# Two pre-norm decoder layers with routed experts: routing moved into the attention batches, x through a ring, the shared expert as slot tiles

### Which function is being tuned?

```python
x = x + attn0(layernorm(x))     # 16 heads of 16, causal, ALiBi
x = x + ffn0(layernorm(x))      # 16 experts (256->128->256), top 2, plus a shared expert
x = x + attn1(layernorm(x))     # 16 heads of 16, causal
x = x + ffn1(layernorm(x))      # 32 experts (256->96->256), top 8 cut at 0.8 cumulative weight

def ffn0(x):                    # ffn1 alike, without the shared expert
    probs = softmax(x @ Wr.T + bias)
    topk_val, topk_idx = top_k(probs, 2)
    w = topk_val / (sum(topk_val) + 1e-9)
    y[e] = (silu(x @ Wg[e]) * (x @ Wu[e])) @ Wd[e]
    return sum_k w[k] * y[topk_idx[k]] + (silu(x @ sWg) * (x @ sWu)) @ sWd
```

### Which lines change?

The routing stage is gone as a stage of its own. Its steps for the tokens of batch b-1 and b-2 are put between the steps of attention batch b, on the same engines and the same two PSUM work banks; the last two batches' routing comes behind the last attention batch. The loop over the inner six batches is written out. x no longer stays in SBUF: batches are loaded into a ring of four and stored to DRAM when their attention is done, and the combine stage loads and stores them again. The shared expert becomes 32 more tiles at the head of layer 0's slot stage, whose results are scattered like the others, and so one more addend in the combine. The expert weights are loaded and split inside the slot stages of both layers, one expert at each of the first steps, all on ACT and DVE.

```diff
--- before.py
+++ after.py
...
+def work_jobs(NG):
+    both = (0, 1)
+    jobs = [("rows", 0)] + [("qkv", 0, t) for t in range(TG)] + [("stack", G, u) for G in (0, 1) for u in (0, 1)]
+    for b in range(NG):
+        for grp in range(H // 4):
+            G = b * (H // 4) + grp
+            if G + 2 < NG * (H // 4):
+                jobs += [("stack", G + 2, 0), ("stack", G + 2, 1)]
+            jobs += [("max", G)]
+            if grp == 0 and b >= 2:
+                jobs += [("logits", b - 2)]
+            if grp == 1 and b < NG - 1:
+                jobs += [("rows", b + 1)] + [("qkv", b + 1, t) for t in range(TG)]
+            if grp == 1 and b >= 2:
+                jobs += [("counts", b - 2)]
+            if grp == 1 and b >= 1:
+                jobs += [("ctx", b - 1, 0), ("ctx", b - 1, 1)]
+            if grp == 2 and b >= 1:
+                jobs += [("ctxT", b - 1), ("proj", b - 1)]
+            if grp == 3 and b >= 1 and b < NG - 1:
+                jobs += [("routed", b - 1)]
+    jobs += [("routed", NG - 2), ("ctx", NG - 1, 0), ("ctx", NG - 1, 1), ("logits", NG - 2), ("ctxT", NG - 1),
+             ("proj", NG - 1), ("counts", NG - 2), ("routed", NG - 1), ("logits", NG - 1), ("counts", NG - 1)]
+    return [(job, {"logits": (0,), "counts": (1,)}.get(job[0], both)) for job in jobs]
+def jobs_before(NG):
...
+        def over_batches(part):
+            for b in range(NG):
+                part(b, b == 0, b == NG - 1)
...
+            def load_x(b):
+                sp.dma_start(x_of(b), x_from[b].rearrange("(t p) d -> p t d", p=P)).then_inc(x_loaded[b % XRING], 16)
+            load_x(0)
...
+            for b in range(1, XRING):
+                load_x(b)
...
+            for r in range(NG):
+                sp.wait_ge(sem["xr_ready"], r + 1)
+                sp.dma_start(x_to[r].rearrange("(t p) d -> p t d", p=P), x_of(r)).then_inc(x_stored[r % XRING], 16)
+                if r + XRING < NG:
+                    sp.wait_ge(x_stored[r % XRING], 16 * (r // XRING + 1))
+                    load_x(r + XRING)
+                if SHARED:
+                    sp.wait_ge(sem["places_ready"], r + 1)
+                    first = keep.SHARED_AT + r * TG
+                    sp.dma_start(keep.xs[first:first + TG].rearrange("n p d -> p n d"),
+                                 xr[:, r % RRING]).then_inc(shared_stored[r % RRING], 16)
+            sp.wait_ge(sem["ends_ready"], 1)
+            for e in range(E):
+                first = sp.value_load(end_u[0:1, e:e + 1], min_val=0, max_val=E * STRIDE - P)
+                sp.dma_start(keep.xs_flat[bass.ds(first, P)], empty[:]).then_inc(sem["padded"], 16)
+            sp.wait_ge(sem["padded"], 16 * (E + 1))
+            for r in range(XRING):
+                sp.wait_ge(x_stored[r], 16 * (NG // XRING))
+            if SHARED:
+                for r in range(RRING):
+                    sp.wait_ge(shared_stored[r], 16 * (NG // RRING))
...
+            def power_r(r):
+                pool.wait_ge(sem["var_r_ready"], r + 1)
+                pool.tensor_tensor(rstd_r[:], mean_var_r[:, :, 1], const.minus_half[:, 0:TG],
+                                   ALU.pow).then_inc(sem["rstd_r_ready"], 1)
+            def scatter(r, part, parts):
+                pool.wait_ge(sem["places_ready"], r + 1)
+                for c in range(part * COLS // parts, (part + 1) * COLS // parts):
+                    col = r * COLS + c
+                    pool.indirect_dma_start(keep.xs_flat, bass.IndirectOffsetOnAxis(keep.place_u[:, col:col + 1], 0),
+                                            xr[:, r % RRING, c // K, :], None).then_inc(scattered[r % RRING], 16)
             power(0)
             add_bias(0)
...
                     if grp == 1 and not last:
                         add_bias(b + 1)
+                    if grp == 3 and not first:
+                        power_r(b - 1)
                     if not (last and grp >= 1):
                         complete_stacks(G + 3, (grp + 3) % GROUPS)
-            over_batches(pool, batch)
+                    r = b - 2 if grp >= 2 else b - 3
+                    if r >= 0:
+                        scatter(r, (grp + 2) % GROUPS, GROUPS)
+            over_batches(batch)
+            for part in (2, 3):
+                scatter(NG - 3, part, GROUPS)
+            power_r(NG - 1)
+            for r in (NG - 2, NG - 1):
+                scatter(r, 0, 1)
+            for r in (NG - 2, NG - 1):
+                pool.wait_ge(scattered[r % RRING], scatters_of(r))
         @block.scalar
...
+                        if grp == 0 and i == 5 and b >= 2:
+                            exps(b - 2)
...
+                        if grp == 3 and i == 8 and not first and not last:
+                            transposed_hi(("routed", b - 1), sem["rT_hi_ready"])
...
+            def row_stats_r(r):
+                dve.drain()
+                for t in range(TG):
+                    dve.bn_stats(stats6_r[:, t, :], x_rows(r, t))
+                dve.drain()
...
+            def normalise_r(r, t):
+                if t == 0:
+                    if r >= RRING:
+                        dve.wait_ge(scattered[r % RRING], scatters_of(r - RRING))
+                        if SHARED:
...
+            def shift_logits(r):
+                dve.wait_ge(work_ready[0], ready(0, "logits", r))
+                raw = psum[:, WORK, 0:TG * E].rearrange("p (t e) -> p t e", t=TG)
+                if router_bias is not None:
+                    ins = dve.tensor_tensor(logits[:], raw, bias_r[:].unsqueeze(1).to_broadcast([P, TG, E]), ALU.add)
+                else:
+                    ins = dve.tensor_copy(logits[:], raw)
+                ins.then_inc(work_read[0], 1)
+                dve.drain()
+                dve.tensor_reduce(row[:], logits[:], X, ALU.max)
+                dve.drain()
+                dve.tensor_tensor(logits[:], logits[:], per_row(row[:]),
...
+            def choose(r):
+                dve.wait_ge(sem["exps_ready"], r + 1)
+                dve.tensor_reduce(row[:], probs_r[:], X, ALU.add)
+                dve.drain()
+                dve.reciprocal(row[:], row[:])
...
+            def mark_choices(r):
+                dve.tensor_tensor(choices[:], const.iota[:, 0:E].unsqueeze(1).unsqueeze(1).to_broadcast([P, TG, K, E]),
+                                  top_if[:, :, 0:K].unsqueeze(3).to_broadcast([P, TG, K, E]), ALU.is_equal)
...
+            def find_places(r):
+                dve.wait_ge(work_ready[1], ready(1, "counts", r))
+                dve.tensor_tensor(places[:], psum[:, WORK + 1, 0:TG * E].rearrange("p (t e) -> p t e", t=TG),
...
+                    if grp == 3 and not first:
+                        row_stats_r(b - 1)
...
+                        if grp == 0 and b >= 2:
+                            if i == 4:
+                                shift_logits(b - 2)
+                            if i == 7:
+                                choose(b - 2)
+                            if i == 8:
+                                mark_choices(b - 2)
...
+                        if grp == 1 and b >= 2 and i == 7:
+                            find_places(b - 2)
...
+                        if grp == 3 and not first and i in (1, 2, 3, 4):
+                            normalise_r(b - 1, i - 1)
...
+                    if grp == 3 and not first and not last:
+                        transposed_lo(sem["rT_hi_ready"], (b - 1) * DC)
+            over_batches(batch)
+            transposed_lo(sem["rT_hi_ready"], (NG - 2) * DC)
             for half in range(2):
-                norm_contexts(tail_number(("ctx", half)), half)
+                norm_contexts(NG - 1, half)
+            shift_logits(NG - 2)
             transposed_lo(cT_hi_ready, (NG - 1) * DC)
-            add_projection(NG - 1, tail_number(("proj",)))
+            choose(NG - 2)
+            mark_choices(NG - 2)
+            add_projection(NG - 1)
+            row_stats_r(NG - 1)
+            find_places(NG - 2)
+            for t in range(TG):
+                normalise_r(NG - 1, t)
+            transposed_lo(sem["rT_hi_ready"], (NG - 1) * DC)
+            shift_logits(NG - 1)
+            choose(NG - 1)
+            mark_choices(NG - 1)
+            find_places(NG - 1)
+            slot_tables()
...
+            def route_rows(r):
+                pe.wait_ge(sem["xr_ready"], r + 1)
+                transpose_rows(xr[:, r % RRING], "routed", r)
+            def route_logits(r):
+                bank_free(0, "logits", r)
+                bank_free(1, "logits", r)
+                for t in range(TG):
+                    tok = slice(t * P, (t + 1) * P)
+                    for c in range(DC):
+                        ins = product3(pe, psum[:, WORK, t * E:(t + 1) * E], xT_hi[:, c, tok], xT_lo[:, c, tok],
+                                       wr_hi[:, c, :], wr_lo[:, c, :], c == 0, c == DC - 1)
+                ins.then_inc(work_ready[0], 1)
+            def count_choices(r):
```

(149 more changed lines are left out.)

865 lines of the change are left out of this document (287 added, 578 removed).

### Where does the old version spend its time?

The page is one execution under the profiler, slowest core; times in us unless marked ns, Lnnn a source line. Parts: engine busy times, 40 slices in busy tenths (PEclk is TensorE's granted clock), DMA queues, the critical chain, the costliest instruction groups (busy, mean ns, idle before and its releaser), DMA issues. The chain is left out here.

```text
span 2461.6 us, 50893 instructions
## 1 busy us (share of the span) xinstructions
PE 1732.0 (70%) x14956; PEld 1370.5 (56%) x14956; DVE 1420.4 (58%) x4208; ACT 1119.0 (45%) x2769; POOL 992.4 (40%) x1768
## 2 busy tenths in 40 slices
PE   4899988988567495388998898843210189999900
PEld 3566666665566494256666666533210179999900
DVE  3555556554565475466666656465340187777778
ACT  1655665556233273156566555600000177777700
POOL 4322232221044364423223222027777566666610
PEclk9998999999666697689999999955555599999955
DMA  3000000000122464200000000072233246666578
GB/s 106 1 1 0 0 0 0 0 0 1 35 93 96 139 186 162 91 1 1 0 0 0 0 0 0 1 267 101 104 134 143 84 148 189 184 192 190 174 305 324
DMA packets 123544, 212.63 MB, mean 86 GB/s; under 512 B 19856, under 2 KB 87184, under 8 KB 123408
## 3 DMA queue, kind: packets, MB, share of 16 engines
q1 hardware_dynamic: 93456, 127.83, 16.3%
q0 software_dynamic: 29952, 83.01, 9.2%
HBM read 112.65 MB, written 98.12 MB: 86 GB/s over the span
## 5 line engine op out<-in xcount | busy, mean ns | idle before, releaser
L351 ACT ACTIVATE attn_probs<-psum 128x512 f32<-128x512 f32 x640 | 353.8, 600 | 273.1 <-PE psum L622 271.3
L1344 POOL DMA_INDIRECT slot_results<-moe_slots_y,moe_slots_to_row x336 | 329.6, 981 | 199.8 <-issue 114.5
L426 DVE TENSOR_REDUCE attn_neg_max<-psum 128x1 f32<-128x512 f32 (+2 forms) x768 | 355.5, 507 | 35.5 <-PE psum L602 6.4
L882 POOL DMA_INDIRECT slot_rows<-moe_route_xn,moe_keep_place_u x288 | 284.9, 989 | 179.2 <-DVE moe_keep_place_u L1059 94.6
L261 POOL TENSOR_TENSOR attn_q_stack<-attn_q_stack,all_ones 128x64 f32<-128x64 f32 x256 | 75.1, 293 | 641.9 <-ACT attn_k_stack L305 641.9
L622 PE MATMUL psum<-attn_qT,attn_kT 52*128 52x512 f32 (+3 forms) x1024 | 306.9, 369 | 0.0
L602 PE MATMUL psum<-attn_kT,attn_qT 50*128 50x512 f32 (+3 forms) x1024 | 293.2, 381 | 0.0
L421 DVE TENSOR_REDUCE attn_neg_max<-psum 128x2 f32<-128x512 f32 x128 | 87.9, 687 | 310.7 <-PE psum L602 310.6
L1498 PE MATMUL psum<-all_ident,moe_slots_xg 128*128 128x128 f32 x672 | 133.0, 280 | 150.5 <-DMA moe_slots_xg<-slot_rows 144.3
L583 PE MATMUL psum<-all_mask_rows,all_mask_sel 64*128 64x128 bf16 (+2 forms) x1280 | 182.1, 236 | 56.1 <-DVE attn_neg_max L426 53.6
L583 PE MATMUL psum<-all_mask_rowsT,all_mask_sel 64*128 64x128 bf16 (+2 forms) x1280 | 198.0, 236 | 26.1 <-ACT attn_qT L346 22.2
(11 more groups left out here) (230 smaller groups left out, 4917.5 us busy)
## 6 DMA issues: line engine op xcount, KB each, us to landing
moe_slots_xg<-slot_rows SPq DMA_DIRECT2D x336, 132.0 KB
moe_combine_yk<-slot_results SPq DMA_DIRECT2D x72, 512.0 KB, 9.5
moe_keep_w_raw<-w_experts SPq DMA_DIRECT2D x8, 1280.0 KB, 16.7
slot_rows<-moe_route_empty SPq DMA_DIRECT2D x50, 132.0 KB, 1.7
moe_route_w_raw<-w_experts SPq DMA_DIRECT2D x17, 384.0 KB, 3.2
slot_results<-moe_slots_y,moe_slots_to_row POOLq DMA_INDIRECT x336, 2.4
slot_rows<-moe_route_xn,moe_keep_place_u POOLq DMA_INDIRECT x288, 2.4
x_spill<-all_x SPq DMA_DIRECT2D x8, 512.0 KB, 5.7
```

The lines of the kernel that those rows point to most:

```text
L351: act.activation(probs[:, grp % 2, i, :], psum[:, PROBB + n % 3, :], ACT.Exp, scale=float(HD) ** -0.5).then_inc(probs_ready, 1)
L426: ins = dve.tensor_reduce(neg_max[:, t, head:head + 1], bank[:, col:col + w], X, ALU.max, negate=True)
L882: pool.indirect_dma_start(keep.xs_flat, bass.IndirectOffsetOnAxis(keep.place_u[:, c:c + 1], 0), xn[:, g % RING, t, :], None).then_inc(scat ...
L1344: pool.indirect_dma_start(keep.ys[0:NS * P + K * NT * P], bass.IndirectOffsetOnAxis(to_row[:, n:n + 1], 0), y[:, n % YRING, :], None).then ...
```

### How long did it take before?

| | us |
|---|---|
| median of 3 runs | 2468.78 (2463.81 to 2471.03) |
| the profiled execution's own time | 2464.07 |
| its span in the profile | 2461.6 |
| PE busy (matmul) | 1732.0 (70%) |
| PE weight load | 1370.5 (56%) |
| DVE busy | 1420.4 (58%) |
| ACT busy | 1119.0 (45%) |
| POOL busy | 992.4 (40%) |

### What did the forecast say?

The prediction took the two routing stages as leaving TensorE idle, GpSimd's scatters pacing layer 1's, and attention as PE-bound. Its terms, -153 -234 +140 -10 +54 +35 +33 = -135, gave about 2330 us, range 2230 to 2420.

### Faster or slower?

Change in run time: -4.0%.

| | before | after |
|---|---|---|
| median, us | 2469.91 (4 runs, 2463.81 to 2471.17) | 2368.26 (4 runs, 2364.94 to 2377.63) |
| ratio | | 0.9597, 95% interval 0.9568 to 0.9627 |
| span of the profiled execution, us | 2461.6 | 2364.8 |

What follows compares the result with a forecast made beforehand.

Steps and rivals of the forecast that it cites:

- routing no longer stands between attention and the slots: Between attention and the slots: 153 us go in layer 0 and 234 us in layer 1, a tail staying behind attention.
- the growth of attention: Attention, both layers: inserted routing adds 10 us a batch, 140 us for 14 batches, less some 10 us for the loops.
- The 32 tiles of the shared expert: Layer 0's slot stage: 32 more tiles at 1.7 us each add 54 us.
- the waits for weights: Slot stages: waits for expert weights add 20 us in layer 0 and 15 in layer 1, both estimates.
- Layer 0's combine: Combine of layer 0: moving 21 MB takes 66 us at 316 GB/s, about 33 us more than before.
- The written-out loop: Attention batches: writing out the loops takes off some 10 us.
- The strongest way to lose: Attention: stalled engines and held-back head stacks cost 30 us a batch, 420 us, time about 2610 us; chance of slower 0.06.

### Why was the prediction right in direction and size, and where it was off?

The forecast was 2330 us in a range of 2230 to 2420; 2368.26 us were measured. The main cause of the gain is the one forecast: routing no longer stands between attention and the slots. The time from the last exponential of attention to the first slot tile fell from 220.0 to 71.3 us in layer 0 and from 360.9 to 120.1 in layer 1, 390 us in all; 387 were forecast. Before, TensorE was busy for 79 of those 361 us while GpSimd issued scatters one behind the other; now 197 of the 288 scatters run under the attention batches, which hardly feel them: with the scatters as the only routing work left in the batches, these took 69.4 us in layer 0 and 71.1 in layer 1, against 69.4 without any.

The term that was mis-sized is the growth of attention: 10 us a batch, "4 to 5 of PE work and the rest in waits for DVE", 140 us, less 10 for the loop. Measured are 185 us, and a full batch went from 71.1 to 85.3 us in layer 0 and from 70.7 to 88.7 in layer 1. The split was wrong too. TensorE's busy time in a full batch grew by 11.9 and 13.6 us in layers 0 and 1, where 4 to 5 were forecast, and its idle time by 2.4 and 4.4, where 5 to 6 were. The forecast priced the steps at the clock that attention had, 0.97 to 0.98, and did not ask whether it would hold. It did not: full batches ran at 0.86 and 0.84, which is 24 and 28 us of a batch at half clock where it had been 4 and 3. Batches of one kernel with the same instructions show the price: 83.66 us with 20.5 us at half clock and 86.99 us with 27.3. In the kernel after, such pairs give 0.4 to 0.5 us for each us at half clock. So the clock makes about 8 to 10 of the 14 us in layer 0 and 10 to 13 of the 18 in layer 1 (an estimate from these pairs; in the edited kernels the pairs scatter more, from under 0.1 to 0.6). By this estimate the rest, 4 to 8 us, is less than the 10 us forecast: what the sum lacked is the price of the clock, not of the steps.

Which steps do it was then asked on the chip. With TensorE's routing steps kept and VectorE's left out a batch took 80 us at a clock of about 0.91; with VectorE's kept and most narrow matmuls left out, 82 and 85 us at about 0.88; with both, 85 and 89 us. So both engines' steps appear to share in it, by one execution of each. Moving them within the batch returned nothing: with the places found later the wait that had stood out went from 3.8 to 0.9 us and came back in the waits for row maxima (2371.19 us), with the router matmuls spread over four score tiles the kernel took 2365.96 us, and with both moves 2365.93 us. What brings the clock down at a given place stays open; no run held the clock up with the routing steps in place, so that the clock makes more than half of the surplus rests on the pairs of batches and is not shown by an edit.

Of the clock itself the trace shows that it fell to half where TensorE had no pause: in a run of 24 narrow router matmuls, with less than 0.3 us of idle time at a stretch in the 6 us ahead and the last longer wait (1.28 us) ended 8.9 us ahead. The Trainium skill (page "TensorE: Matmul & The Clock Gate", section "HAM oscillation — how this bites in real kernels") puts the swinging of the clock down to long idle gaps, DMA waits of about 3 to 5 us in its example. Here full batches of layer 0 spent 20 to 27 us at half clock with no gap over 2.1 us (layer 1 has one of up to 3.8 us a batch), so the measurement differs. The same page of the Trainium skill tells in its section "A second HAM failure mode: psum-queue depth-cycling" of a kernel that swings by many short idle times between groups of matmuls. The sum of short idle times does not tell the cases apart here: 9.2 of 87.0 us in a batch of layer 0 at a clock of 0.84, and 7.3 of 69.4 us, the same share, in the kernel before with its loop written out, at 1.00.

The other terms came out near their size, in part by luck. The 32 tiles of the shared expert and the waits for weights cost 59 us in layer 0's slots (54 + 20 forecast); the trace names no wait of TensorE for weights there, so most of the 20 did not come. Layer 1's slots grew by 15 us, the number forecast for such waits, but the waits that the trace puts down to weights are 0.7 us; TensorE's busy time grew by 8.7 us and its time at half clock from 16 to 45, so that sum is luck. Layer 0's combine grew by 32 us (33 forecast), from 44.5 to 76.1, where the forecast had it from 33 to 66. The written-out loop was put at 10 us; the kernel before with that change alone gained 14 us (7 to 21). The total came nearer than the attention term did, 38 us off and not 55, because layer 0's slots gave 15 us back.

The strongest way to lose was 30 us a batch, from routing pieces that stall the engines of the score pipeline and from scatters that hold back GpSimd's head stacks. A full batch grew by 14 and 18 us, but TensorE's idle time in it by only 2.4 and 4.4, so the stall came in small part. The scatters alone cost 0 and 1.8 us.

### What carries over to other kernels?

Work of a stage that leaves the main engine idle is worth hiding under a stage that is bound by it, if what is hidden runs on another engine: the scatters cost 0 to 2 us a batch, the few us of matmuls and vector steps most of 16 to 19. When small steps are put into the queues of a pipeline that runs at full clock, price them at a lower clock as well, and read that price from batches of one kernel that hold the same instructions. A wait that is moved out of one place is a gain only if no other wait of the batch takes it up.

### What did the runs show of the hardware?

- In the profiled executions the loop over the batches cost clock, not turns: written out, every inner batch took 69.4 us at a granted clock of 1.00, where in the loop the same 616 matmuls took 69.5 us at 1.00 and up to 76.4 us at 0.89. One execution of each was profiled, and the runs of the two kernels overlap (2435.54 to 2461.77 against 2453.73 to 2475.28 us). Why the clock falls in the loop was not tried.
- The narrow router matmuls (32 columns) started every 0.11 us at full clock and every 0.21 us at half, so they follow the clock although few columns go through.
- One indirect scatter took 0.96 us on GpSimd (median) under attention just as in the routing stage, with VectorE busy for 62% of a batch of layer 1 beside it (55.59 of 89.87 us).
